# A graph attention kernel on one core: each stream of sums gets a PSUM bank of its own, and what follows the sums goes stream by stream

## The chip, the cores and the metric

The kernel runs on one core of a Trainium2 chip. The metric is the device time of one launch in microseconds. Three runs of the kernel before gave 535.06, 535.17 and 535.18; their median is 535.17 us.

## What is computed

The reference, cut to what matters (50000 nodes, 25000 edges sorted by destination, 96 features in 8 heads of 12):

```
h = relu(layernorm(x))
K, Q, V = h @ Wk + bk, h @ Wq + bq, h @ Wv + bv        # per node, 8 heads of 12
E = edge_attr @ We + be                                 # per edge
score = exp(clip(sum_in_head(K[src] * Q[dst] / sqrt(12) * E), -5, 5))
wV = segment_sum(V[src] * score, dst)                   # 96 sums per node
Z  = segment_sum(score, dst)                            # 8 sums per node
out = x + wV / (Z + 1e-6)
```

## The kernel before

**Tiles and streams.** The edges lie in 196 tiles of 128. The list is cut into two halves, the streams k = 0 and k = 1, and a pair j (0 to 97) is tile j of either stream. Since the edges are sorted, the destinations of one tile fall into a window of 384 consecutive nodes. For each pair the kernel fetches the source and destination rows of x by four indirect DMAs (POOL, L314), takes the layernorm statistics of them (DVE, L518), normalises (ACT, L336), turns the rows (PE, L403; ACT copies them out, L345), projects them (PE, L412), forms the scores and messages (DVE L565, L570, L575, L582; ACT L356; DVE L586), and sums the messages into the window by one-hot matrices (one-hots: DVE L594, ACT L364 and L368; sums: PE L453 and, for nodes shared with the tile before, L456).

**After the sums.** One stream's sums are 3 x 104 columns: S = 3 nodes to a partition, each with 96 message sums and 8 sums Z. Both streams' sums lie in one pair of PSUM banks, 6 and 7, which are used again for every pair; pair 95 (PR - 3) uses banks 0 and 1, and pair 97, the last, banks 2 and 3. The steps of pair j are `z_up` (ACT L374, Z + 1e-6 for both streams, 48 numbers to a partition), `z_inverse` (DVE L603, reciprocal of the 48), `means` (DVE L607, quotient of 576 numbers, in place in PSUM), `finish` (DVE L614, x is added, 576 numbers), and two stores of 144 KB by SP (L265). PE starts the sums of the next pair when `finish` is done: `need(pe, rows_ok, ...)` at L447.

**Order.** Nothing is planned at run time. Each engine runs an order written by hand, one iteration i after the other, and waits on semaphores. The order of DVE in one iteration is

```
times_q(i), messages(i-1), newton0, z_inverse(i-2), times_e(i), means(i-2),
newton1, finish(i-2), head_sums(i), newton2, clips(i), shifts, onehots(i),
moments(i+5), halves, spreads
```

The four small steps `newton0` to `shifts` finish the layernorm statistics of two pairs at once and run in odd iterations only; `halves` and `spreads` begin them and run in even iterations only. ACT runs, in an iteration, `z_up(i-2)`, `turn(i+2)`, `onehots1(i+1)`, `queries(i+1)`, `scores(i)`, four `relu` of pair i+3 and, in even iterations, `spread` (L324, L327). PE runs `transposes(i+2)`, `project(i+1)`, `sums(i-1)`. POOL only issues gathers, in a ring of 14 pairs, and SP fetches the rows of x for the windows (L255, five pairs ahead) and the edge attributes (L244), and stores.

**The last pair.** Its windows for both streams take messages of three tiles each. `last_sums` (L416) first writes zeros to the two banks by two matmuls with 512 columns (L422) and then adds 16 products onto them (L430). After the last store SP waits for both stores, then for `flag`, then loads a number `bad` that says whether the input needs a slow path (L278 to L283).

Of the kernel before, what the change touches and what calls it, by code (L numbers as in the profile page):

```python
# [5 lines left out]
def gnn_edge_attention(nc, x, src, dst, edge_attr, wq, bq, wk, bk, we, be, wv, bv, out):  # L6
# [8 lines left out]
    ALU = mybir.AluOpType  # L15
# [3 lines left out]
    P = 128  # L19
# [4 lines left out]
    C = D + H  # L24
# [21 lines left out]
    with ctx:  # L46
# [67 lines left out]
        left = sb("left", [P, TILES])  # L114
        zero = sb("zero", [P, 4 * P])
        fhot = [sb(f"fhot{b}", [P, FG, FN]) for b in range(2)]
# [9 lines left out]

        def acc(j):
            lo = {PR - 3: 0, PR - 1: 2 + 2 * (PR % 2)}.get(j, 6)
            return ps[:, lo:lo + 2, :].rearrange("p b (q c) -> p (b q) c", c=P)[:, 0:2 * S, 0:C]

# [88 lines left out]
        def _(sp):  # L219
# [37 lines left out]
            def store(j, k):  # L257


                if k == 0:  # L260
                    sp.wait_ge(rows_ok, j + 1)
                need(sp, stored[k], 16 * j)
                if k == 0 and j == PR - 1:
                    sp.wait_ge(stored[1], 16)
                sp.dma_start(window(out, starts.pop((j, k))), xw[:, j % XW, k, :]).then_inc(stored[k], 16)  # L265
# [6 lines left out]
            for j in range(PR):  # L272
                at(fetch, j + AHEAD)
                if j % EL == EL - 4 and (j + 11) // EL < LAPS:
                    edges((j + 11) // EL)
                store(j, 0)
                store(j, 1)
            for k in range(2):  # L278
                sp.wait_ge(stored[k], 16 * PR)

            sp.wait_ge(flag, 1)
            unfit = sp.value_load(bad[0:1, 0:1])
            with sp.If(unfit != 0):  # L283
# [36 lines left out]
        def _(act):  # L320
# [37 lines left out]
            def onehots1(j):  # L358

                if j == 0:  # L360
                    act.wait_ge(drel_ok, 1)
                if j == PR - 1:
                    return
                nc.scalar.activation(gap1[:, j % 2, :], woff[:, :], ACT.Abs,  # L364
                                     bias=ndrel[:, 2 * j + 1:2 * j + 2]).then_inc(gap1_ok, 1)
                act.wait_ge(gap1_ok, j + 1)
                need(act, acc_ok, j - 2)
                nc.scalar.activation(hot1[:, j % 3, :], gap1[:, j % 2, :], ACT.Relu, bias=1.0,  # L368
                                     scale=-1.0).then_inc(onehot1_ok, 1)

            def z_up(j):
                act.wait_ge(acc_ok, j + 1)
                need(act, zinv_ok, j)
                nc.scalar.activation(zeps[:, :, :], acc(j)[:, :, D:C], ACT.Copy, bias=1e-6).then_inc(zeps_ok, 1)  # L374

# [17 lines left out]
        def _(pe):  # L393
# [22 lines left out]
            def last_sums():  # L416

                pe.wait_ge(msg_ok, PR - 1)
                pe.wait_ge(last_ok, 1)
                lo = 2 + 2 * (PR % 2)  # L420
                for b in range(2):
                    nc.tensor.matmul(ps[:, lo + b, :], ones[:, :], zero[:, :], start=True, stop=False)  # L422
                for n in range(3):
                    if n == 2:
                        pe.wait_ge(msg_ok, PR)
                    for k in range(2):
                        for s in range(S):
                            if (k, n) == (0, 1) and s < S - 1:
                                continue
                            last = nc.tensor.matmul(acc(PR - 1)[:, S * k + s, :],  # L430
                                                    hotf[:, 3 * k + n, s * P:(s + 1) * P], msgs[:, LAST[k][n], :],
                                                    start=False, stop=n == 2 and S * k + s in (3, 2 * S - 1))
                last.then_inc(acc_ok, 1)

            def sums(j):
# [7 lines left out]
                if j == PR - 3:  # L443

                    pe.wait_ge(t_ok, PR)
                else:
                    need(pe, rows_ok, j if j < PR - 3 else j - 1)  # L447
                for k in range(2):
                    for s in range(S):
                        to = acc(j)[:, S * k + s, :]  # L450
                        goes_on = s == 0 and j > 0
                        which = hot[:, b, :] if k == 0 else hot1[:, j % 3, :]
                        last = nc.tensor.matmul(to, which[:, s * P:(s + 1) * P], msgs[:, 2 * j + k, :],  # L453
                                                start=True, stop=not goes_on)
                        if goes_on:
                            last = nc.tensor.matmul(to, carry[:, b, k, :], msgs[:, 2 * j - 2 + k, :],  # L456
                                                    start=False, stop=True)
                last.then_inc(acc_ok, 1)

# [20 lines left out]
            with pe.If(unfit != 0):  # L480
                pe.sem_inc(hot_free, 2)
                fsum = ps[0:FN, 0, 0:C]
                with pe.Fori(0, FTILES) as n:
                    pe.wait_ge(facc_free, n + 1)
                    nc.tensor.matmul(fsum, ones[:, 0:FN], zero[:, 0:C], start=True, stop=False)
                    with pe.Fori(0, TILES // (2 * FG)) as g:
                        for b in range(2):
# [5 lines left out]
                            last.then_inc(hot_free, 1)  # L493
                    nc.tensor.matmul(fsum, ones[:, 0:FN], zero[:, 0:C], start=False, stop=True).then_inc(facc_ok, 1)

        @block.vector
        def _(dve):
# [91 lines left out]
            def onehots(j):  # L589
                b = j % 2  # L590
                if j == PR - 1:
                    return
                need(dve, acc_ok, j - 1)
                V.tensor_scalar(hot[:, b, :], woff[:, :], drel[:, 2 * j:2 * j + 1], None, ALU.is_equal)  # L594
                V.tensor_copy(carry[:, b, :, 0], tail[:, 2 * j:2 * j + 2]).then_inc(onehot_ok, 1)
# [4 lines left out]

            def z_inverse(j):
                dve.wait_ge(zeps_ok, j + 1)
                V.reciprocal(zinv[:, :, :], zeps[:, :, :]).then_inc(zinv_ok, 1)  # L603

            def means(j):
                dve.wait_ge(zinv_ok, j + 1)
                V.tensor_tensor(by_head(acc(j)[:, :, 0:D]), by_head(acc(j)[:, :, 0:D]), wide(zinv[:, :, :]),  # L607
                                ALU.mult).then_inc(mean_ok, 1)

            def finish(j):  # L610
                dve.wait_ge(mean_ok, j + 1)
                dve.wait_ge(xw_in[j % XW], (j // XW + 1) * 32)
                slot = xw[:, j % XW, :, :].rearrange("p k (s d) -> p (k s) d", s=S)
                V.tensor_tensor(slot, acc(j)[:, :, 0:D], slot, ALU.add).then_inc(rows_ok, 1)  # L614
# [155 lines left out]
```

## Time and profile before

| | |
|---|---|
| median of three runs | 535.17 us |
| the profiled execution's own time | 534.31 us |
| its span in the trace | 532.4 us |
| mean granted clock of TensorE | 0.978 of full speed |
| the core's 16 DMA engines | 165 GB/s in the mean |

A profile is that of one execution. A row of a timeline gives the start of an instruction or of a run of equal ones in microseconds from the span's start, its duration, the engine, the line, what it writes and reads, and in square brackets how long the engine was idle before it and for whom. On DVE the recorded durations of neighbours overlap by some 0.08 us, so what an instruction takes away from the engine is the distance from its start to the next start. PE is the matmul, PEld the weight load, ACT ScalarE, DVE VectorE, POOL GpSimd, SPq the queue that SyncE issues DMAs from. DMA waits are given as `<-DMA`; `issue` is time in which the engine waited for nothing that the profile shows.

### The profile page before, as it was taken

To read this page: it belongs to the slowest core of one execution; us is meant where nothing else is said; L and a number is where in the kernel's file an instruction comes from. 1 tells how busy PE (TensorE), PEld (TensorE's weight loads), DVE (VectorE), ACT (ScalarE), POOL (GpSimd) and SP (SyncE) were. 2 spreads that over 40 slices of the span, in tenths; PEclk is the share of its full clock that TensorE was granted. 3 is DMA by queue.
4 is the path that set the end of the run, shared out by engine and by line. 5 is a ranking of instruction groups with operands and counts; after the bars stand their busy time and mean duration, and the time that the engine had idled before them with its cause. 6 is when DMAs were issued, how large, how long until landed. Compare 5 with 4: busy or idle time off the path is not lost.

```text
span 532.4 us, 12786 instructions
## 1 busy us (share of the span) xinstructions
PE 453.8 (85%) x3356; PEld 418.3 (79%) x3356; DVE 462.2 (87%) x1869; ACT 399.0 (75%) x1077; POOL 374.0 (70%) x403
## 2 busy tenths in 40 slices
PE   1279998988999998988988989998998898988994
PEld 0168888878988887888888878888888788887883
DVE  6558999997899998989989969999998899998784
ACT  0368888887688887888788858888888688887750
POOL 6777777777777777777777777777777777777100
PEclk9999999998899999999999979999999899999899
DMA  4633755757457567575575655665756557655422
GB/s 104 182 83 97 212 164 162 220 159 201 142 162 216 161 172 205 151 212 166 151 210 165 168 167 166 192 190 153 227 161 184 163 168 203 175 164 142 127 86 68
DMA packets 96586, 87.90 MB, mean 165 GB/s; under 512 B 39676, under 2 KB 90242, under 8 KB 96514
## 3 DMA queue, kind: packets, MB, share of 16 engines
q1 hardware_dynamic: 83106, 67.78, 43.0%
q0 software_dynamic: 12544, 19.29, 14.5%
q8 instruction: 28, 0.46, 0.4%
q14 instruction: 44, 0.36, 0.2%
q10 hardware_dynamic: 864, 0.00, 0.1%
HBM read 58.12 MB, written 28.90 MB: 163 GB/s over the span
## 4 chain that ended last, share of the span: by engine, by line
POOL 53%; issue 20%; DVE 9%; PE 8%; ACT 5%; DMA 3%; POOLq 0%; SPq 0%
POOL xs L314 27%; POOL xd L314 26%; ACT hb L336 3%; PE ps L453 3%; DMA xd<-in_x_dram,idx 3%; DVE ps L607 2%; DVE xw L614 2%; PE ps L403 1%; DVE zinv L603 1%; PE ps L412 1%; PE ps L456 1%; DVE stats L518 1%; PE ps L430 1%; ACT gap L364 1%; ACT lnv L324 0%
## 5 line engine op out<-in xcount | busy, mean ns | idle before, releaser
L314 POOL DMA_INDIRECT xs<-in_x_dram,idx x196 | 186.1, 949 | 60.7 <-issue 58.2
L314 POOL DMA_INDIRECT xd<-in_x_dram,idx x196 | 186.2, 950 | 59.8 <-issue 59.8
L453 PE MATMUL ps<-msgs,hot 128*128 128x104 f32 x1164 | 187.3, 285 | 29.9 <-DVE xw L614 25.1
L453 PEld LDWEIGHTS ps<-msgs,hot 128*128 128x128 f32 x1164 | 157.5, 197 | 42.5 <-issue 41.4
L412 PE MATMUL ps<-w_all,tT 97*128 97x96 f32 (+1 forms) x1176 | 172.5, 298 | 8.6 <-DVE msgs L586 7.5
L412 PEld LDWEIGHTS ps<-w_all,tT 97*128 97x128 f32 x1176 | 164.9, 197 | 13.1 <-issue 10.8
L345 ACT ACTIVATE tT<-ps 96x768 f32<-96x768 f32 x98 | 79.0, 806 | 49.6 <-PE ps L403 48.4
L403 PE MATMUL ps<-ident,hb 128*96 128x128 f32 x392 | 77.0, 292 | 18.4 <-ACT hb L336 13.4
L336 ACT ACTIVATE hb<-xs,nmr,rstd 128x96 f32<-128x96 f32 x196 | 79.5, 453 | 0.8 <-DVE nmr L559 0.8
L336 ACT ACTIVATE hb<-xd,nmr,rstd 128x96 f32<-128x96 f32 x196 | 79.5, 453 | 0.0
L456 PE MATMUL ps<-msgs,carry 128*128 128x104 f32 x384 | 76.2, 281 | 0.0
L614 DVE TENSOR_TENSOR xw<-ps,xw 128x576 f32<-128x576 f32 x98 | 74.2, 757 | 1.8
L607 DVE TENSOR_TENSOR ps<-ps,zinv 128x576 f32<-128x576 f32 x98 | 73.8, 753 | 0.1
L403 PEld LDWEIGHTS ps<-ident,hb 128*96 128x96 f32 x392 | 42.2, 131 | 34.8 <-ACT hb L336 29.8
L603 DVE RECIPROCAL zinv<-zeps 128x48 f32<-128x48 f32 x98 | 44.3, 452 | 21.4 <-ACT zeps L374 20.5
L518 DVE BATCH_NORM_STATS2 stats<-xs 128x6 f32<-128x96 f32 x196 | 40.5, 248 | 23.3 <-DMA xd<-in_x_dram,idx 23.2
L456 PEld LDWEIGHTS ps<-msgs,carry 128*128 128x128 f32 x384 | 60.1, 197 | 0.0
L364 ACT ACTIVATE gap<-woff,ndrel 128x384 f32<-128x384 f32 x97 | 58.5, 603 | 0.0
L403 PE MATMUL ps<-ident,ea 128*96 128x128 f32 x196 | 55.3, 282 | 0.0
L368 ACT ACTIVATE hot<-gap 128x384 f32<-128x384 f32 x97 | 50.7, 523 | 3.1
L594 DVE TENSOR_SCALAR hot<-woff,drel 128x384 f32<-128x384 f32 x97 | 42.5, 438 | 0.0
L518 DVE BATCH_NORM_STATS2 stats<-xd 128x6 f32<-128x96 f32 x196 | 39.3, 242 | 0.0
(91 smaller groups left out, 396.1 us busy)
## 6 DMA issues: line engine op xcount, KB each, us to landing
xw<-in_x_dram SPq DMA_DIRECT2D x196, 144.0 KB, 2.2
out_dram<-xw SPq DMA_DIRECT2D x196, 144.0 KB
ea<-in_edge_attr_dram SPq DMA_DIRECT2D x27, 336.0 KB
xs<-in_x_dram,idx POOLq DMA_INDIRECT x196
xd<-in_x_dram,idx POOLq DMA_INDIRECT x196
ea<-in_edge_attr_dram SPq DMA_DIRECT2D x1, 288.0 KB
erow<-in_src_dram SPq DMA_DIRECT2D x1, 49.0 KB
erow<-in_dst_dram SPq DMA_DIRECT2D x1, 49.0 KB
```

The costliest lines, as they stand in the source:

```text
L314: nc.gpsimd.indirect_dma_start(into[:, j % RING, k, :], None, x[:, :], bass.IndirectOffsetOnAxis(ap=which, axis=0),).then_inc(gathered[j % ...
L336: last = nc.scalar.activation(hb[:, j % 2, 2 * half + k, :], (xs, xd)[half][:, j % RING, k, :], ACT.Relu, bias=nmr[:, b, n:n + 1], scale=r ...
L345: nc.scalar.activation(tT[0:D, b, :, :], ps[0:D, 0:2, 0:3 * P], ACT.Copy).then_inc(t_ok, 1)
L364: nc.scalar.activation(gap1[:, j % 2, :], woff[:, :], ACT.Abs, bias=ndrel[:, 2 * j + 1:2 * j + 2]).then_inc(gap1_ok, 1)
L368: nc.scalar.activation(hot1[:, j % 3, :], gap1[:, j % 2, :], ACT.Relu, bias=1.0, scale=-1.0).then_inc(onehot1_ok, 1)
L403: last = nc.tensor.transpose(ps[0:D, k, part * P:(part + 1) * P], what, ident[:, :])
L412: last = nc.tensor.matmul(ps[:, 2 + 2 * b + k, lo:hi], tT[:, b, k, part * P:(part + 1) * P], w_all[:, lo:hi], start=True, stop=True)
L453: last = nc.tensor.matmul(to, which[:, s * P:(s + 1) * P], msgs[:, 2 * j + k, :], start=True, stop=not goes_on)
L456: last = nc.tensor.matmul(to, carry[:, b, k, :], msgs[:, 2 * j - 2 + k, :], start=False, stop=True)
L518: last = V.bn_stats(stats[:, b, 4 * (j % 2) + 2 * half + k, :], part[:, j % RING, k, :])
L607: V.tensor_tensor(by_head(acc(j)[:, :, 0:D]), by_head(acc(j)[:, :, 0:D]), wide(zinv[:, :, :]), ALU.mult).then_inc(mean_ok, 1)
L614: V.tensor_tensor(slot, acc(j)[:, :, 0:D], slot, ALU.add).then_inc(rows_ok, 1)
```

## The change

`acc(j, k)` is now the bank of one stream. Everything after the sums is done once for each stream: PE signals `acc_ok` after each stream's sums, ACT's `z_up` makes two activations of 24 numbers, DVE makes two reciprocals of 24, two quotients of 288, two additions of 288, and SP waits for each stream's rows on its own. PE waits for `finish` of the same stream only. The two streams' steps stand at different places of DVE's order. In `last_sums` the zero matmuls are gone; the first product to each bank starts it. SP reads `flag` and `bad` ahead of the waits for the last stores. The rest of the diff adapts counts, and shrinks the tensor `zero`.

```
-        def acc(j):
+        def acc(j, k):
             lo = {PR - 3: 0, PR - 1: 2 + 2 * (PR % 2)}.get(j, 6)
-            return ps[:, lo:lo + 2, :].rearrange("p b (q c) -> p (b q) c", c=P)[:, 0:2 * S, 0:C]
+            return ps[:, lo + k, 0:W].rearrange("p (q c) -> p q c", c=P)[:, :, 0:C]
...
-                if k == 0:
-                    sp.wait_ge(rows_ok, j + 1)
+                sp.wait_ge(rows_ok, 2 * j + k + 1)
...
+            sp.wait_ge(flag, 1)
+            unfit = sp.value_load(bad[0:1, 0:1])
             for k in range(2):
                 sp.wait_ge(stored[k], 16 * PR)
-
-            sp.wait_ge(flag, 1)
-            unfit = sp.value_load(bad[0:1, 0:1])
...
             def z_up(j):
-                act.wait_ge(acc_ok, j + 1)
-                need(act, zinv_ok, j)
-                nc.scalar.activation(zeps[:, :, :], acc(j)[:, :, D:C], ACT.Copy, bias=1e-6).then_inc(zeps_ok, 1)
+                for k in range(2):
+                    act.wait_ge(acc_ok, 2 * j + k + 1)
+                    need(act, zinv_ok, 2 * j + k - 1)
+                    nc.scalar.activation(zeps[:, S * k:S * k + S, :], acc(j, k)[:, :, D:C], ACT.Copy,
+                                         bias=1e-6).then_inc(zeps_ok, 1)
...
-                lo = 2 + 2 * (PR % 2)
-                for b in range(2):
-                    nc.tensor.matmul(ps[:, lo + b, :], ones[:, :], zero[:, :], start=True, stop=False)
...
-                                                    start=False, stop=n == 2 and S * k + s in (3, 2 * S - 1))
-                last.then_inc(acc_ok, 1)
+                                                    start=n == 0 and s == 0, stop=n == 2 and s == S - 1)
+                        if n == 2:
+                            last.then_inc(acc_ok, 1)
...
-                else:
-                    need(pe, rows_ok, j if j < PR - 3 else j - 1)
-                for k in range(2):
+                for k in range(2):
+                    if j != PR - 3:
+                        need(pe, rows_ok, 2 * (j if j < PR - 3 else j - 1) + k - 1)
...
-                last.then_inc(acc_ok, 1)
+                    last.then_inc(acc_ok, 1)
...
-            def z_inverse(j):
-                dve.wait_ge(zeps_ok, j + 1)
-                V.reciprocal(zinv[:, :, :], zeps[:, :, :]).then_inc(zinv_ok, 1)
...
+            def z_inverse(j, k):
+                dve.wait_ge(zeps_ok, 2 * j + k + 1)
+                V.reciprocal(zinv[:, S * k:S * k + S, :], zeps[:, S * k:S * k + S, :]).then_inc(zinv_ok, 1)
+
+            def means(j, k):
+                dve.wait_ge(zinv_ok, 2 * j + k + 1)
+                V.tensor_tensor(by_head(acc(j, k)[:, :, 0:D]), by_head(acc(j, k)[:, :, 0:D]),
+                                wide(zinv[:, S * k:S * k + S, :]), ALU.mult).then_inc(mean_ok, 1)
+
+            def finish(j, k):
+                dve.wait_ge(mean_ok, 2 * j + k + 1)
+                if k == 0:
+                    dve.wait_ge(xw_in[j % XW], (j // XW + 1) * 32)
+                slot = xw[:, j % XW, k, :].rearrange("p (s d) -> p s d", d=D)
+                V.tensor_tensor(slot, acc(j, k)[:, :, 0:D], slot, ALU.add).then_inc(rows_ok, 1)
+
+            def stream(stage, k):
+                return lambda j: stage(j, k)
 
             def work(i):
                 at(times_q, i)
                 at(messages, i - 1)
+                at(stream(z_inverse, 0), i - 2)
                 group(newton0, i + 3)
-                at(z_inverse, i - 2)
+                at(stream(means, 0), i - 2)
+                at(stream(z_inverse, 1), i - 2)
+                at(stream(finish, 0), i - 2)
                 at(times_e, i)
-                at(means, i - 2)
+                at(stream(means, 1), i - 2)
                 group(newton1, i + 3)
-                at(finish, i - 2)
+                at(stream(finish, 1), i - 2)
                 at(head_sums, i)
```

## Rows read from the trace of the kernel before

**Rows 1.** The page, busy time by engine; then the chain that ended last.

```profile
PE 453.8 (85%) x3356; PEld 418.3 (79%) x3356; DVE 462.2 (87%) x1869; ACT 399.0 (75%) x1077; POOL 374.0 (70%) x403
...
POOL 53%; issue 20%; DVE 9%; PE 8%; ACT 5%; DMA 3%; POOLq 0%; SPq 0%
```

**Rows 2.** Timeline of POOL (start us, duration us): last issue of pairs 0 and 97.

```profile
7.67 0.94 POOL L314 DMA_INDIRECT xd<-in_x_dram,idx  x1 [0.30 <-issue]
...
494.22 0.94 POOL L314 DMA_INDIRECT xd<-in_x_dram,idx  x1 [0.30 <-issue]
```

**Rows 3.** Timeline of DVE: statistics of pairs 12, 95 and 97.

```profile
72.26 0.41 DVE L518 BATCH_NORM_STATS2 stats<-xs 128x6 f32<-128x96 f32 x2
...
487.56 0.42 DVE L518 BATCH_NORM_STATS2 stats<-xs 128x6 f32<-128x96 f32 x2 [0.88 <-DMA xd<-in_x_dram,idx]
...
498.54 0.41 DVE L518 BATCH_NORM_STATS2 stats<-xs 128x6 f32<-128x96 f32 x2
```

**Rows 4.** Timeline of DVE, one even and one odd iteration.

```profile
335.95 0.45 DVE L603 RECIPROCAL zinv<-zeps 128x48 f32<-128x48 f32 x1 [0.32 <-ACT zeps L374]
...
336.54 0.75 DVE L607 TENSOR_TENSOR ps<-ps,zinv 128x576 f32<-128x576 f32 x1
337.32 0.76 DVE L614 TENSOR_TENSOR xw<-ps,xw 128x576 f32<-128x576 f32 x1
338.00 0.34 DVE L575 TENSOR_REDUCE ssum<-kqe 128x16 f32<-128x192 f32 x1
338.37 0.17 DVE L582 TENSOR_SCALAR clip<-ssum 128x16 f32<-128x16 f32 x1
...
340.95 0.45 DVE L603 RECIPROCAL zinv<-zeps 128x48 f32<-128x48 f32 x1
...
342.19 0.15 DVE L547 SCALAR_TENSOR_TENSOR nwt<-nwt,rst 128x8 f32<-128x8 f32 x1
...
343.37 0.17 DVE L582 TENSOR_SCALAR clip<-ssum 128x16 f32<-128x16 f32 x1
...
344.57 0.34 DVE L565 TENSOR_TENSOR kq<-ps,qs 128x192 f32<-128x192 f32 x1
344.83 0.35 DVE L586 TENSOR_TENSOR msgs<-ps,msgs 128x192 f32<-128x192 f32 x1
345.50 0.45 DVE L603 RECIPROCAL zinv<-zeps 128x48 f32<-128x48 f32 x1 [0.32 <-ACT zeps L374]
```

**Rows 5.** Timeline of DVE: a reciprocal seven such double iterations later.

```profile
403.07 0.45 DVE L603 RECIPROCAL zinv<-zeps 128x48 f32<-128x48 f32 x1 [0.33 <-ACT zeps L374]
```

**Rows 6.** Timeline of ACT in the stretch of rows 4.

```profile
336.62 0.81 ACT L345 ACTIVATE tT<-ps 96x768 f32<-96x768 f32 x1 [0.70 <-PE ps L403]
...
340.72 0.19 ACT L374 ACTIVATE zeps<-ps 128x48 f32<-128x48 f32 x1
```

**Rows 7.** Waits (total us, times, longest us): PE for the accumulators.

```profile
PE ps L453 <- DVE xw L614: 25.1, 53, 0.6
```

**Rows 8.** Timeline of the tail: DVE, PE and SP's queue.

```profile
509.74 0.45 DVE L603 RECIPROCAL zinv<-zeps 128x48 f32<-128x48 f32 x1 [1.04 <-ACT zeps L374]
...
517.87 0.47 PE L453 MATMUL ps<-msgs,hot 128*128 128x104 f32 x2 [0.52 <-DVE msgs L586]
...
519.74 1.90 PE L422 MATMUL ps<-zero,ones 128*128 128x512 f32 x4
...
520.60 0.36 DVE L586 TENSOR_TENSOR msgs<-ps,msgs 128x192 f32<-128x192 f32 x1 [0.28 <-ACT msgs L356]
...
521.47 3.71 PE L430 MATMUL ps<-msgs,hotf 128*128 128x104 f32 x32
...
526.76 0.76 DVE L614 TENSOR_TENSOR xw<-ps,xw 128x576 f32<-128x576 f32 x1
527.54 0.81 SPq L265 DMA_DIRECT2D out_dram<-xw  x2
```

**Rows 9.** Waits of SP's queue in the last 12 us.

```profile
SPq L281 <- DMA out_dram<-xw: 3.3, 1, 3.3
```

More of the change, by code:

```diff
@@ L114, in gnn_edge_attention @@
         left = sb("left", [P, TILES])
-        zero = sb("zero", [P, 4 * P])
+        zero = sb("zero", [P, C])
         fhot = [sb(f"fhot{b}", [P, FG, FN]) for b in range(2)]
@@ L366, in onehots1 @@
                 act.wait_ge(gap1_ok, j + 1)
-                need(act, acc_ok, j - 2)
+                need(act, acc_ok, 2 * (j - 2))
                 nc.scalar.activation(hot1[:, j % 3, :], gap1[:, j % 2, :], ACT.Relu, bias=1.0,
@@ L429, in last_sums @@
                                 continue
-                            last = nc.tensor.matmul(acc(PR - 1)[:, S * k + s, :],
+                            last = nc.tensor.matmul(acc(PR - 1, k)[:, s, :],
                                                     hotf[:, 3 * k + n, s * P:(s + 1) * P], msgs[:, LAST[k][n], :],
-                                                    start=False, stop=n == 2 and S * k + s in (3, 2 * S - 1))
-                last.then_inc(acc_ok, 1)
+                                                    start=n == 0 and s == 0, stop=n == 2 and s == S - 1)
+                        if n == 2:
+                            last.then_inc(acc_ok, 1)
             def sums(j):
@@ L445, in sums @@
                     pe.wait_ge(t_ok, PR)
-                else:
-                    need(pe, rows_ok, j if j < PR - 3 else j - 1)
                 for k in range(2):
+                    if j != PR - 3:
+                        need(pe, rows_ok, 2 * (j if j < PR - 3 else j - 1) + k - 1)
                     for s in range(S):
-                        to = acc(j)[:, S * k + s, :]
+                        to = acc(j, k)[:, s, :]
                         goes_on = s == 0 and j > 0
@@ L484, in _ @@
                     pe.wait_ge(facc_free, n + 1)
-                    nc.tensor.matmul(fsum, ones[:, 0:FN], zero[:, 0:C], start=True, stop=False)
+                    nc.tensor.matmul(fsum, ones[:, 0:FN], zero[:, :], start=True, stop=False)
                     with pe.Fori(0, TILES // (2 * FG)) as g:
@@ L493, in _ @@
                             last.then_inc(hot_free, 1)
-                    nc.tensor.matmul(fsum, ones[:, 0:FN], zero[:, 0:C], start=False, stop=True).then_inc(facc_ok, 1)
+                    nc.tensor.matmul(fsum, ones[:, 0:FN], zero[:, :], start=False, stop=True).then_inc(facc_ok, 1)
         @block.vector
@@ L592, in onehots @@
                     return
-                need(dve, acc_ok, j - 1)
+                need(dve, acc_ok, 2 * (j - 1))
                 V.tensor_scalar(hot[:, b, :], woff[:, :], drel[:, 2 * j:2 * j + 1], None, ALU.is_equal)
@@ L599, in last_onehot @@
                 return last
-            def z_inverse(j):
-                dve.wait_ge(zeps_ok, j + 1)
-                V.reciprocal(zinv[:, :, :], zeps[:, :, :]).then_inc(zinv_ok, 1)
[L605 to L614, printed above, removed]
+            def z_inverse(j, k):
[13 more added lines that the diff above has]
+                return lambda j: stage(j, k)
             def work(i):
```

## The prediction, made before the change was run

> **What bounds the kernel now.** I read the page's busy times and its chain, then the timelines of POOL and DVE, then the waits, then the tail. By busy time DVE leads (87%), PE is next (85%), but the chain that ended last is POOL for 53% and "issue", mostly the gaps between POOL's gathers, for 20% [rows 1]. POOL issues a gather, pauses 0.30 us, issues the next. From pair 0's last issue at 7.67 to pair 97's at 494.22 are 97 pairs: (494.22 - 7.67) / 97 = 5.016 us a pair [rows 2]. Nothing downstream slows it, for the ring is 14 pairs deep. So the span is gathers at 5.016 us a pair, and behind them a pipeline of eight iterations: pair 97's statistics are read at 498.54 and the last sums are added until 527.52 [rows 3, 8].
>
> DVE is the nearest rival of POOL. When it is behind the gathers, it takes 403.07 - 335.95 = 67.12 us for seven double iterations [rows 4, 5]: 9.59 us for two, 4.795 for one. That is 0.22 below POOL's 5.016, and with it DVE makes up for every late start; at 487.56 it waited 0.88 for a gather [rows 3]. In these two iterations DVE is busy but for 0.32 us at the reciprocal of 345.50, where Z comes late because ACT does the four relus first [rows 4]. The whole question is what the change does to 4.795.
>
> **The split steps, in every iteration.** Three instructions become six. Their price is the distance from start to start. With 192 elements it is 344.83 - 344.57 = 0.26. With 576 it is 338.00 - 337.32 = 0.68 for `finish`. The slope is that of about one element a nanosecond, so 288 elements take (0.68 - 0.26) / 384 x 96 + 0.26 = 0.365; I take 0.36 for the quotient and 0.375 for the addition. An instruction that needs its predecessor's result waits for the end of it: `means` to `finish` is 0.78 in the even iteration, where nothing stands between, though the recorded duration is 0.75 [rows 4]. A reciprocal of 48 lasts 0.45, and with `times_e` behind it takes 0.59 [rows 4]; with `times_e` at 0.21 to 0.26 the reciprocal itself takes 0.33 to 0.38. One of 24 is an estimate: 0.20 to 0.21 taken, 0.30 long.
>
> Even iteration, from the first reciprocal to `clips`. Before: 338.37 - 335.95 = 2.42. After: reciprocal 0 to quotient 0, adjacent and dependent, 0.30 + 0.03 = 0.33; quotient 0 0.36; reciprocal 1, addition 0 and `times_e` 0.21 + 0.375 + 0.21 = 0.80; quotient 1 before its own addition 0.36 + 0.13 = 0.49; addition 1 0.375; `head_sums` to `clips` 338.37 - 338.00 = 0.37. Sum 2.725, so +0.305.
>
> Odd iteration. Before: 343.37 - 340.95 = 2.42, of which 343.37 - 342.19 = 1.18 is `newton1` to `clips`. After: 0.33 (`newton0` now fits into this gap), 0.36, 0.80, 0.36, and 1.18 less 0.68 plus 0.375 = 0.875: sum 2.725, +0.305 again. `newton0` is no longer ahead of the reciprocal, but that began at 340.95 only because ACT's Z of 340.72 ended at 340.91 [rows 4, 6]; it can begin 0.02 earlier.
>
> Two iterations: 9.59 + 0.305 + 0.305 - 0.02 = 10.18, or 5.09 for one. This is above POOL's 5.016. **DVE becomes the bound**, and the gathers run ahead of it.
>
> The statistics of pair 97 follow from this. Pair 12 is read at 72.26 [rows 3]; DVE is behind the gathers there already, and the six iterations 2 to 7 have each lengthened by 0.30: 74.1. Then 85 iterations of 5.09 are 432.7, which gives 506.8, against 498.54. That is **+8.3**.
>
> Bounds of 5.09. From below: if splitting cost nothing, 4.795, and POOL would stay the bound. If the adjacent reciprocal cost 0.20 in place of 0.33, 5.03 to 5.04. From above: were each of the two free-standing boundaries held up by 0.12 as `means` and `finish` are, 5.3, and the span some 18 us longer; but 342.19 and 338.00 show that neighbours that don't depend on each other overlap, so I take what lies near these rows. 0.01 in this number is 0.85 us of span.
>
> What hides the rest in these iterations. ACT's second `z_up` costs some 0.1 to 0.2 and stands before `turn`, which waits 0.70 for PE in the even iteration [rows 6]; without that cover it would come onto the path of every iteration. PE's wait for the accumulators, 25.1 us in 53 waits [rows 7], nearly disappears: the first stream's sums need only addition 0, over a microsecond earlier. It is worth nothing while DVE sets the pace, since PE then waits for the relus. SP issues each store as before; the first goes earlier by the second addition, and behind it only the fetch for six pairs later waits.
>
> **The tail.** From 498.54 to the end, on DVE, ACT and PE in turn. (a) In iterations 93 and 94 the chain still goes through DVE: +0.3 each. Later DVE has idle time, 1.04 at 509.74 [rows 8] and PE's own work fills the time; the 0.52 that PE waits for messages before the sums of pair 96 (517.87) takes up most of the 0.6. Net +0.1, between -0.5 and +0.6. (b) The zero matmuls go: 521.47 - 519.74 = 1.73 off PE's path [rows 8]. What is late next are the messages of pair 97, ready at 520.96. They are wanted by the last six of 16 products, at 519.9 + 0.1 + 10 x 3.71 / 16 = 522.3, so they are not late, and the saving is whole. Were they late by a DVE delay of more than 1.3 us, (b) would shrink. (c) After the last product, at 521.47 + 3.71 = 525.18, to 527.52 it is 2.34 now. Stream 0 is complete three products earlier, 0.7 us, but DVE is then still with pair 96's second half and takes both streams nearly in a row: its reciprocal 0 can start some 0.3 before the last product ends, and from there it is 0.33 + 0.36 + 0.21 + 0.375 + 0.49 + 0.46 = 2.225 to the end of addition 1, so 1.93 after the last product. That is -0.4, between 0 and -0.8. (d) The second store's issue no longer stands behind the first: both take 0.81 after 527.54 [rows 8], so -0.4. (e) SP waits 3.3 for the stores [rows 9] and ends some 0.7 later; the flag and its load move under the 3.3: -0.3, between 0 and -0.6. Sum of the tail 0.1 - 1.73 - 0.4 - 0.4 - 0.3 = **-2.7**.
>
> **The sum.** The profiled execution: span 532.4, own time 534.31, 1.9 around it. 532.4 + 8.3 - 2.7 = 538.0, own time 539.9. The median before is 0.86 above that execution, so 540.8 us, about 1% slower. Break-even is where pair 97's statistics come 2.7 late, at 501.24: (501.24 - 74.1) / 85 = 5.025 an iteration.
>
> **Rival A: POOL stays the bound, and only the tail is felt (faster).** It holds if the iteration is at most 5.016. For it speaks that this needs only 0.075 less than I work out; that the 24-element reciprocal stands in no row; and that reciprocal 0 comes earlier in the order. Against it: DVE has 0.32 idle in two iterations, and that idle time is ACT's and not PE's, so the earlier sums don't free it. Then pair 97's statistics are at 497.6 to 498.5, the tail gives -2.7: 531.5 to 532.5 us.
>
> The step on which A hangs most is what an instruction pays for waiting on its neighbour: `means` takes 0.78 in the even iteration, with `finish` waiting behind it, and 342.19 - 340.95 - 0.59 = 0.65 in the odd one, with `newton1` behind it [rows 4]. The Trainium skill, VectorE: DVE Perf Modes, section "The DRAIN you can't avoid", holds that the next instruction never starts before the pipe is empty and that the semaphore costs nothing extra. By it the adjacent pairs would be 0.13 cheaper each, the iteration 4.95, and the result A's. The trace does not agree: neighbours' recorded durations overlap by 0.08 where there is no wait, and not where there is one.
>
> **Rival B: the same within 0.2%.** 5.02 to 5.035 an iteration: the loss in the loop and the gain in the tail cancel, 534 to 536.
>
> **Rival C: worse than forecast.** Every half pays for its predecessor's end: 5.2 an iteration or more, 85 x 0.11 = 9 us above the forecast, 550. The orders with an instruction between speak against it.
>
> **Rival D: the tail does not do what it says.** PE could wait for pair 97's messages; then (b) is lost and the time is 542.5.
>
> **How the numbers follow.** A measurement tells 0.2%, about 1.1 us, from no change. The forecast with D 0.66, C 0.06, B 0.06, A 0.22. Faster 0.22, same 0.06, slower 0.72. The predicted time is the forecast's, 540.8; its own range is 537.5 (5.05) to 545.5 (5.145). A holds over 0.2, so the range goes down into it, to 532.0.
>
> **What would show it.** Right: DVE busy above 92% of the span; reciprocals of equal parity 10.1 to 10.3 us apart over the middle; no DVE waits for gathers after 100 us; statistics of pair 97 near 507, while POOL's last issue stays at 494; PE's wait for `finish` under 5 us; the last products begin as soon as pair 96's sums end; 25 to 27 us from pair 97's statistics to the last addition. Wrong: gather waits that go on to the end (A), start-to-start distances of the halves of 0.45 and more (C), or PE idle ahead of the last six products (D).

## The result: 0.6% faster where 1% slower was forecast

The changed kernel took 531.15 us in the median of nine runs (529.81 to 535.03), the kernel before 535.18 in nine runs beside them (533.80 to 536.97). The ratio is 0.9938, 95% interval 0.9913 to 0.9963. Twelve more runs of the changed kernel gave 532.1 us and a ratio of 0.9964 (0.9944 to 0.9985). So the change is worth 2 to 4 us. The forecast was 540.8 us, and 531.15 lies outside its range of 532.0 to 545.5; the repeat's 532.1 lies at its very edge.

The profiled execution of the changed kernel is the longest of the nine: own time 535.03, span 533.2. Its rows are read for durations and distances; for the sum I use the profile of the repeat, own time 532.44, span 530.6, near its median.

The page of the changed kernel, busy times and the chain that ended last:

```profile
PE 429.3 (81%) x3352; PEld 407.2 (76%) x3352; DVE 483.9 (91%) x2163; ACT 403.9 (76%) x1175; POOL 375.9 (70%) x403
...
DVE 61%; ACT 17%; issue 14%; POOL 3%; PE 3%; DMA 1%; ACTq 0%; SPq 0%
```

Against [rows 1] the chain has turned over, from POOL's 53% to DVE's 61% with ACT's 17%. That part of the forecast came: DVE, in a loop with ACT, sets the pace, and DVE waits for no gather after 100 us, where the kernel before waited 14.0 us in 16 waits. PE's 25.1 us of waiting for the accumulators [rows 7] are gone; it waits for the relus instead (85.0 us, before 13.4). But the pace is not the 5.09 us an iteration that was forecast. The timeline of DVE in the changed kernel, one even and one odd iteration:

```profile
370.66 0.30 DVE L603 RECIPROCAL zinv<-zeps 128x24 f32<-128x24 f32 x1
371.00 0.47 DVE L607 TENSOR_TENSOR ps<-ps,zinv 128x288 f32<-128x288 f32 x1
371.37 0.29 DVE L603 RECIPROCAL zinv<-zeps 128x24 f32<-128x24 f32 x1
371.58 0.40 DVE L615 TENSOR_TENSOR xw<-ps,xw 128x288 f32<-128x288 f32 x1
371.89 0.35 DVE L570 TENSOR_TENSOR kqe<-ps,kq 128x192 f32<-128x192 f32 x1
372.16 0.46 DVE L607 TENSOR_TENSOR ps<-ps,zinv 128x288 f32<-128x288 f32 x1
372.65 0.46 DVE L615 TENSOR_TENSOR xw<-ps,xw 128x288 f32<-128x288 f32 x1
...
373.40 0.18 DVE L582 TENSOR_SCALAR clip<-ssum 128x16 f32<-128x16 f32 x1
...
375.95 0.30 DVE L603 RECIPROCAL zinv<-zeps 128x24 f32<-128x24 f32 x1 [0.15 <-ACT zeps L373]
...
378.69 0.17 DVE L582 TENSOR_SCALAR clip<-ssum 128x16 f32<-128x16 f32 x1
...
380.66 0.30 DVE L603 RECIPROCAL zinv<-zeps 128x24 f32<-128x24 f32 x1
```

The even iteration is as forecast, the odd one is not. From the first reciprocal to the clip step: 373.40 - 370.66 = 2.74 and 378.69 - 375.95 = 2.74, forecast 2.725 twice. From clip to the next reciprocal, even: 2.55, before 2.58 [rows 4], taken as 2.56. Odd: 380.66 - 378.69 = **1.97**, where it was 345.50 - 343.37 = 2.13 [rows 4] and was taken over unchanged. Two iterations take 10.00 us, not 10.18. (The four distances of the forecast, 2.725 + 2.56 + 2.725 + 2.13, make 10.14; the other 0.04 is discussed at the end.)

The table shows where the time lies, in us from the start of the span, all from the timelines. The iterations are the 85 between the statistics of pairs 12 and 97.

| kernel | two iterations, median | pair 12 read | pair 97 read | last addition ends | span ends |
|---|---|---|---|---|---|
| before | 9.6 when behind | 72.26 | 498.54 | 527.52 | 532.4 |
| forecast | 10.18 | 74.1 | 506.8 | about 533.8 | 538.0 |
| changed, profiled | 10.02 | 76.89 | 504.31 | 530.96 | 533.2 |
| changed, repeat | 10.01 | 76.23 | 501.70 | 528.37 | 530.6 |

### The profile page after: what moved, and what is told of

The parts are those of the page before. It is cut to its first block, busy times and chain, and to the rows that moved or that the text cites. A ratio compares the mean times of both kernels' runs of the same rounds, so it can differ in the third digit from the quotient of the medians.

```text
span 533.2 us, 13364 instructions
## 1 busy us (share of the span) xinstructions
PE 429.3 (81%) x3352; PEld 407.2 (76%) x3352; DVE 483.9 (91%) x2163; ACT 403.9 (76%) x1175; POOL 375.9 (70%) x403
## 4 chain that ended last, share of the span: by engine, by line
DVE 61%; ACT 17%; issue 14%; POOL 3%; PE 3%; DMA 1%; ACTq 0%; SPq 0%
DVE xw L615 14%; ACT hb L334 11%; DVE zinv L603 11%; DVE ps L607 8%; DVE stats L518 6%; DVE ssum L575 5%; DVE kqe L570 5%; DVE hot L594 3%; DVE clip L582 3%; ACT lnv L322 3%; ACT zeps L373 2%; POOL xs L312 1%; DVE dvar L535 1%; POOL xd L312 1%; PE ps L412 1%
## 5 line engine op out<-in xcount | busy, mean ns | idle before, releaser
L312 POOL DMA_INDIRECT xd<-in_x_dram,idx x196 | 188.4, 961 | 59.8 <-issue 59.8
L453 PE MATMUL ps<-msgs,hot 128*128 128x104 f32 x1164 | 183.4, 280 | 0.1
L453 PEld LDWEIGHTS ps<-msgs,hot 128*128 128x128 f32 x1164 | 157.6, 193 | 1.4 <-DVE msgs L586 0.3
L607 DVE TENSOR_TENSOR ps<-ps,zinv 128x288 f32<-128x288 f32 x196 | 90.3, 461 | 2.5
L615 DVE TENSOR_TENSOR xw<-ps,xw 128x288 f32<-128x288 f32 x196 | 83.4, 426 | 1.8
L456 PE MATMUL ps<-msgs,carry 128*128 128x104 f32 x384 | 74.2, 275 | 0.0
L603 DVE RECIPROCAL zinv<-zeps 128x24 f32<-128x24 f32 x196 | 58.3, 297 | 16.2 <-ACT zeps L373 12.7
L456 PEld LDWEIGHTS ps<-msgs,carry 128*128 128x128 f32 x384 | 58.3, 192 | 0.0
L354 ACT ACTIVATE msgs<-clip 128x16 f32<-128x16 f32 x98 | 21.1, 216 | 34.9 <-DVE clip L582 33.9
```

The lines of the kernel that those rows point to most:

```text
L312: nc.gpsimd.indirect_dma_start(into[:, j % RING, k, :], None, x[:, :], bass.IndirectOffsetOnAxis(ap=which, axis=0),).then_inc(gathered[j % ...
L603: V.reciprocal(zinv[:, S * k:S * k + S, :], zeps[:, S * k:S * k + S, :]).then_inc(zinv_ok, 1)
L607: V.tensor_tensor(by_head(acc(j, k)[:, :, 0:D]), by_head(acc(j, k)[:, :, 0:D]), wide(zinv[:, S * k:S * k + S, :]), ALU.mult).then_inc(mean ...
L615: V.tensor_tensor(slot, acc(j, k)[:, :, 0:D], slot, ALU.add).then_inc(rows_ok, 1)
```

## The experiments

**The changed kernel once more.**

> The changed kernel once more, for the profile of an execution near its median; the one profiled so far took 535.03 us, the longest of nine, and its second and fourth gathered pairs landed late. If the late start of that execution is what sets it apart: 531 us, the statistics of pair 97 at 501 to 502 us instead of 504.3, two iterations 10.0 us apart as before. If it is the pace of the iterations that varies: two iterations 9.95 us or less apart.

Measured: 532.1 us, ratio 0.9964 (0.9944 to 0.9985). Pair 97 is read at 501.70 and two iterations take 10.01 us, as in the first profile, so the typical iteration is 5.0 us in either. The first profile is longer because 85 iterations took 427.4 us instead of 425.5: up to pair 50 or so two iterations mostly take 10.10 us in it and only then 10.01, and what lengthens that stretch was not found. Its POOL issued the last gather at 496.39, in the repeat at 494.83. The late start was not what sets it apart: the repeat has it too. I had expected the other way round.

**Each half of PE's and ACT's earlier start, alone and together.** Three kernels, each the changed kernel with waits put back. The first lets Z of stream 0 wait for both streams' sums:

```
-                    act.wait_ge(acc_ok, 2 * j + k + 1)
+                    act.wait_ge(acc_ok, 2 * j + (2 if j < PR - 1 else k + 1))
```

> One wait put back: ACT's Z of stream 0 waits for both streams' sums, in all pairs but the last. Theory 1: the odd iteration became 0.16 us shorter than forecast because Z no longer waits for PE's last sums behind ACT's relus. PE starts earlier now anyway, so where its sums end well ahead of the relus this wait costs nothing, and the gain came from the earlier start of PE and not from the earlier signal: two iterations 10.0 us, time as the changed kernel. Theory 2: the earlier signal itself is the gain: two iterations 10.16 us, and 0.08 x 85 = 6.8 us longer, 538 us. Theory 3: the waits have no part in it and the halves are cheaper than forecast: 10.0 us as well, but then the distance from reciprocal to the clip step would be below 2.70 us in the changed kernel.

The second lets PE's sums of stream 0 wait for both additions:

```
-                        need(pe, rows_ok, 2 * (j if j < PR - 3 else j - 1) + k - 1)
+                        need(pe, rows_ok, 2 * (j if j < PR - 3 else j - 1))
```

> The changed kernel with PE's sums of stream 0 waiting for both streams' additions, as before the change; every other step is as in the changed kernel. Theory 1, as it stands after the first runs: the forecast of 10.18 us for two iterations missed 0.16 because in the kernel before PE's sums ended at the same moment as ACT's relus, so that Z waited 0.12 for either; in the changed kernel PE begins its sums half a microsecond earlier and Z follows the relus at once. With PE held back to the second addition the sums end late again: two iterations 10.15 us or more, 0.075 x 85 = 6 us above the changed kernel, 537 to 539 us. Rival: ACT's order alone makes the distance, PE has no part in it: 10.0 us, no change in time.

The third has both edits:

> The changed kernel with both waits put back at once: PE's sums of stream 0 wait for both additions, and ACT's Z waits for both streams' sums. Each alone left two iterations at 10.00 us. In the kernel before Z starts 0.04 us after the last sums in every odd iteration, in the changed kernel 0.87 after them, with PE late alone 0.09 ahead of their end. If the forecast's missing 0.16 us is this wait of Z for PE, relieved by either edit alone: with both back Z starts behind the sums again, two iterations 10.12 to 10.25 us, 6 to 10 us above the changed kernel, 537 to 541 us. If it is not this wait: 10.00 us again.

Measured: Z late 532.9 us (ratio 0.9965, 0.9941 to 0.9989), two iterations 9.99. PE late 532.83 us (0.9948, 0.9931 to 0.9966), two iterations 10.00. Both 538.8 us (1.0071, 1.0043 to 1.0099), two iterations 10.135, pair 97 read at 508.54. The six runs of this last kernel fall into two groups, three at 537.0 to 537.2 and three at 540.4 to 540.7 us; the profile is of one of the upper group, and why there are two was not found. Even the lower group is clearly above the 532.1 of the changed kernel.

So my first theory, that PE's earlier start alone made the difference, fell: with PE late nothing changed. The timelines show why. First the kernel before, PE and ACT at the end of an odd iteration: the first of PE's sums (L453), which wait for the joined addition, the last relus (L336), the last of PE's sums and Z (L374):

```profile
343.22 0.44 PE L453 MATMUL ps<-msgs,hot 128*128 128x104 f32 x2 [0.55 <-DVE xw L614]
344.41 0.81 ACT L336 ACTIVATE hb<-xd,nmr,rstd 128x96 f32<-128x96 f32 x2
344.61 0.61 PE L453 MATMUL ps<-msgs,hot 128*128 128x104 f32 x4
345.26 0.21 ACT L374 ACTIVATE zeps<-ps 128x48 f32<-128x48 f32 x1
```

The changed kernel, the same instructions, two Z at once:

```profile
377.53 0.39 PE L453 MATMUL ps<-msgs,hot 128*128 128x104 f32 x2
378.98 0.61 PE L453 MATMUL ps<-msgs,hot 128*128 128x104 f32 x4
379.74 0.81 ACT L334 ACTIVATE hb<-xd,nmr,rstd 128x96 f32<-128x96 f32 x2
380.46 0.24 ACT L373 ACTIVATE zeps<-ps 128x24 f32<-128x24 f32 x2
```

With PE late:

```profile
376.89 0.81 ACT L334 ACTIVATE hb<-xd,nmr,rstd 128x96 f32<-128x96 f32 x2
377.09 0.61 PE L453 MATMUL ps<-msgs,hot 128*128 128x104 f32 x4
377.60 0.32 ACT L373 ACTIVATE zeps<-ps 128x24 f32<-128x24 f32 x2
```

With both late:

```profile
372.42 0.81 ACT L334 ACTIVATE hb<-xd,nmr,rstd 128x96 f32<-128x96 f32 x2
372.63 0.61 PE L453 MATMUL ps<-msgs,hot 128*128 128x104 f32 x4
373.27 0.27 ACT L373 ACTIVATE zeps<-ps 128x24 f32<-128x24 f32 x2
```

Before, PE's sums end at 344.61 + 0.61 = 345.22, and Z starts 0.04 after them and 0.85 after the start of the last two relus. In the changed kernel PE is done at 379.59, Z starts 0.87 later and 0.72 behind the relus' start. With PE late its sums end at 377.70, after Z has started, for Z needs only the first stream's. With both edits the picture is the one of before, 0.04 and 0.85, and from clip to the next reciprocal it is 373.50 - 371.38 = 2.12 again. The ends of matmuls are modelled in a profile, so the 0.04 alone would show little; the four kernels side by side do. Without a late PE Z starts 0.72 behind the relus' start, so before the change 0.13 of its delay was PE's: PE's sums had waited 0.55 for the joined addition and ended together with the relus, and I had read the wait as ACT's alone. Either of two independent parts of the change removes it; taking away both brings it back with +0.13 in two iterations. Such a cause is not found by undoing one part at a time.

The third kernel's 538.8 us lie inside the forecast's range. Its profile's span is 8.3 us above the repeat's: 5.9 come in the 85 iterations (431.4 against 425.5), 0.9 before them, and 1.5 behind pair 97's statistics.

**The loop's split alone.** The changed kernel with the zero matmuls and the late flag put back:

```
+                for b in range(2):
+                    nc.tensor.matmul(ps[:, lo + b, :], ones[:, :], zero[:, :], start=True, stop=False)
...
-            sp.wait_ge(flag, 1)
-            unfit = sp.value_load(bad[0:1, 0:1])
             for k in range(2):
                 sp.wait_ge(stored[k], 16 * PR)
+            sp.wait_ge(flag, 1)
+            unfit = sp.value_load(bad[0:1, 0:1])
```

> The changed kernel with the two zero matmuls and the late read of the flag put back, so that of the change only the split by stream is left. If the tail's steps add up as they were worked out: 1.73 + 0.3 above the changed kernel, 533.2 us. If the products of the last pair wait for messages anyway, only 0.3 above it. If the flag's read was worth more than 0.3 us, up to 534.

Measured: 534.92 us, ratio 1.0017 (0.9993 to 1.0040): the split by stream alone is worth nothing that can be told from zero. That is 2.8 above the changed kernel measured beside it, more than the 2.0 expected; the runs of either kernel spread over 4 to 5 us, so I don't read the rest. In its profile the last addition ends at 527.78 and the span at 530.3, so 2.52 us after it, against 4.88 before and 2.23 in the repeat of the changed kernel: by these three profiles the flag is worth 0.29, and the split stores 2.4. The forecast had 0.4 for the stores. From pair 97's statistics (499.60) to the last addition's end it is 28.18 us here and 26.67 in the repeat, so the zero matmuls cost 1.51 in this pair of kernels.

**Zero matmuls and flag, each alone, on the kernel before.** The zero matmuls are left out and the first product to each bank starts it:

```
-                for b in range(2):
-                    nc.tensor.matmul(ps[:, lo + b, :], ones[:, :], zero[:, :], start=True, stop=False)
...
-                                                    start=False, stop=n == 2 and S * k + s in (3, 2 * S - 1))
+                                                    start=n == 0 and S * k + s in (0, 4), stop=n == 2 and S * k + s in (3, 2 * S - 1))
```

> The kernel before without the zero matmuls; the first product to each bank starts it. If their 1.73 us lie on the path and pair 97's messages are ready for the last products: from pair 97's statistics to the last addition's end 27.3 us instead of 28.98, time 1.7 us less, 533.3. If the messages are late: 0.5 or less.

Measured: 532.39 us, ratio 0.9964 (0.9941 to 0.9986). Pair 97 is read at 499.37 and the last addition ends at 526.62: 27.25 us instead of 28.98, 1.73 less, as worked out from [rows 8]. That the profile meets 1.73 so closely is luck in part, since the other pair of kernels gives 1.51. This edit alone gives most of what the whole change gives.

The flag is read ahead of the waits for the stores, nothing else:

```
+            sp.wait_ge(flag, 1)
+            unfit = sp.value_load(bad[0:1, 0:1])
             for k in range(2):
                 sp.wait_ge(stored[k], 16 * PR)
-
-            sp.wait_ge(flag, 1)
-            unfit = sp.value_load(bad[0:1, 0:1])
```

> The kernel before with the flag read ahead of the waits for the last stores, nothing else. From the last addition's end to the span's end it was 4.88 us before and 2.24 in the changed kernel, 2.52 with the flag late and the stores by stream. If the read costs 0.3: 4.6 here, and 0.3 us less in time, which can hardly be told. If the 4.88 was an accident of one execution (a trickle of data until 531.5 after the stores' bulk had ended at 529.5): 2.9 or so here. If the two stores issued together are what makes it long: 4.6.

Measured: 535.31 us, ratio 0.9990 (0.9974 to 1.0007), no change that can be told. From the last addition's end (527.89) to the span's end (532.7) are 4.8 us. So the 4.88 of before was no accident, and the read of the flag is not what filled it: here it is worth 0.07, not 0.29.

**The last two stores together.** The changed kernel, with SP waiting for both additions before the last pair's stores:

```
-                sp.wait_ge(rows_ok, 2 * j + k + 1)
+                sp.wait_ge(rows_ok, 2 * j + (k + 1 if j < PR - 1 else 2))
```

> The changed kernel, but SP waits for both streams' additions of the last pair before it issues either of its two stores. From the end of the last addition to the end of the span it was 4.88 us in the kernel before and 2.24 in the changed one, and 0.28 of that is the flag. If two stores issued back to back are what makes the end long: 4.5 us and 2.3 us more time, 534 us. If only the place of the second issue counts, as was forecast: 2.7 us, 0.4 more time.

Measured: 533.83 us, ratio 0.9978 (0.9956 to 1.0001), 1.7 above the 532.1 of the changed kernel's repeat. The profile is clearer than the time: the last addition ends at 530.59 and the span at 535.2, 4.6 us, against 2.24. SP's waits for the stores at the end, here and then in the changed kernel:

```profile
SPq L280 <- DMA out_dram<-xw: 2.9, 1, 2.9
```

```profile
SPq L280 <- DMA out_dram<-xw: 1.1, 1, 1.1
```

What the DMA engines do meanwhile, in the kernel before (stretch, its length, busy times of the engines, granted clock, DMA share and GB/s):

```profile
528.00:529.00 1.00, 0.00 (x0) 0.00 (x0) 0.00 (x0) 0.00 (x0) 0.00 (x0) 1.00 0.62 197
529.00:530.00 1.00, 0.00 (x0) 0.00 (x0) 0.00 (x0) 0.00 (x0) 0.00 (x0) 0.90 0.33 105
530.00:531.00 1.00, 0.00 (x0) 0.00 (x0) 0.00 (x0) 0.00 (x0) 0.00 (x0) 0.50 0.06 15
```

and in the changed one:

```profile
531.50:532.00 0.50, 0.00 (x0) 0.00 (x0) 0.00 (x0) 0.00 (x0) 0.00 (x0) 1.00 0.32 108
532.00:532.50 0.50, 0.00 (x0) 0.00 (x0) 0.00 (x0) 0.00 (x0) 0.00 (x0) 1.00 0.69 220
532.50:533.20 0.70, 0.00 (x0) 0.00 (x0) 0.00 (x0) 0.00 (x0) 0.00 (x0) 1.00 0.00 0
```

Before, the bulk of both stores is through at 530, and then at most 15 GB/s trickle for over a microsecond, for which SP waits. In the changed kernel the last store ends at full rate. In all five kernels whose last two stores are issued back to back SP waits 2.9 to 3.6 us at the end; in the other four, too, the bulk ends first and at most 21 GB/s follow. In the nine where the two additions end 0.9 us apart the wait is 1.1 to 1.4 us. So it is the joint issue that makes the end long; what makes the last packets late was not found.

**One more DVE instruction in every iteration**, in the changed kernel and in the kernel before. It sets an unused tensor to zero:

```
                 at(onehots, i)
+                if 0 <= i < PR:
+                    V.memset(idle[:, 0:192], 0.0)
```

> The changed kernel with one more instruction on DVE in every iteration, which sets 192 numbers of an unused tensor to zero, 0.15 to 0.2 us from start to start. If DVE is the bound of the changed kernel's iterations: 85 to 98 times as much on the span, 13 to 18 us, 545 to 550 us. If POOL is the bound: no change.

> The same additional instruction in the kernel before. If POOL sets its pace and DVE, at 4.8 us when it is behind, only follows: 4.8 + 0.15 to 0.2 is just below 5.016, so the span grows by what the tail's eight iterations and a lost reserve cost, 1 to 4 us. If DVE is the bound there too: 13 to 18 us as in the changed kernel.

Measured: the changed kernel goes to 540.58 us (four runs, ratio 1.0085 to the kernel before, 1.0052 to 1.0118), 8.5 above the repeat's 532.1 (the spans of the two profiles are 7.4 apart); the kernel before stays, 534.53 us (0.9987, 0.9972 to 1.0003), where I had expected 1 to 4 us more. In its profile DVE waits for gathers for 7.4 us after 100 us, where it was 14.0, so most of the instruction's time seems to come out of this reserve. So a DVE instruction costs time in the one and not in the other: DVE's loop is the bound of the changed kernel's iterations, and POOL is that of the kernel before. My size was off: the instruction takes 0.11 to 0.13 from start to start (372.16 to 372.27 and 376.76 to 376.89 us in its profile), not 0.15 to 0.2, and two iterations go from 10.01 to 10.13, by one instruction and not by two. In the odd iteration the way from clip to the next reciprocal leads over ACT's relus, and DVE has time to spare beside it.

**The tail's part without the loop's.** The kernel before in all pairs but the last; the last pair by stream, without zero matmuls, flag early. Against the changed kernel, from DVE's order (the rest of the edit joins the two streams again in the other pairs):

```
             def stream(stage, k):
-                return lambda j: stage(j, k)
+                return lambda j: stage(j, k) if j == PR - 1 else None
+
+            def whole(stage):
+                return lambda j: stage(j, None) if j < PR - 1 else None
...
                 group(newton0, i + 3)
+                at(whole(z_inverse), i - 2)
                 at(stream(means, 0), i - 2)
```

> The kernel before with one quotient, one addition, one reciprocal for both streams in every pair but the last; the last pair goes by stream, without zero matmuls, with the flag read early. If DVE is the bound in the changed kernel's iterations and the loop's split gives nothing: DVE takes 4.8 us an iteration when it is behind, statistics of pair 97 at 497.6 to 499 us, and the whole tail gain, so 2 to 3 us below the changed kernel: 528 to 530 us. If POOL is the bound in both: the same as the changed kernel within 0.5 us.

Measured: **529.78 us**, ratio 0.9905 (0.9881 to 0.9929), faster than both kernels. The chain of its profile (own time 528.25):

```profile
POOL 57%; issue 20%; DVE 8%; PE 6%; ACT 4%; DMA 3%; POOLq 0%; SPq 0%; ACTq 0%
```

POOL is the bound again, and DVE waits for gathers for 13.8 us after 100 us; pair 97 is read at 497.25, 26.70 us before the last addition's end, as far as in the changed kernel (26.67), and the span ends 2.55 later. So the whole gain of the tail is there without the loop's split. By the times the split in the loop costs 2.3 us (532.1 against 529.78; the intervals of the two ratios don't meet). The profiles can't say it more finely: pair 97 is read at 501.70 in the changed kernel and at 499.60 with the loop's split alone, but from 497.25 to 500.94 in the six kernels without it.

The same with the last two pairs by stream (`j >= PR - 2` in place of `j == PR - 1`):

> The version that beat both kernels, with the last two pairs by stream instead of the last one. If pair 96's joined quotient and addition stand in the way of pair 97's first stream: up to 0.4 us less, 529.4 us. If DVE is free ahead of the last sums: no change, 529.8.

Measured: 529.96 us, ratio 0.9901 (0.9880 to 0.9921): no change, and 26.69 us from pair 97's statistics to the last addition's end against 26.70. DVE is free enough ahead of the last sums.

## Why the prediction was wrong, step by step

The sum of the forecast against the repeat of the changed kernel, from the table: span 538.0 against 530.6, so 7.4 too much. Of this, 5.1 lie ahead of pair 97's statistics (7.2 too much in the 85 iterations, 2.1 too little before them), 0.3 between these and the last addition, 2.0 behind it. The rest of the way from 540.8 to 531.15 is no step of the working: 0.9 was added because the profiled execution of before lay below its median, and the repeat's profile lies 1.3 above 531.15.

- **What bounds, and that it turns over: right.** DVE waits for no gather after 100 us, its chain is 61%, and one more instruction on DVE costs time only in the changed kernel. POOL's pace is no constant, though. Without waiting for anything it took 4.996 to 5.025 us a pair behind pair 13 in the kernels with an iteration of 5.0, and 5.05 in the two with 5.07, where the last gather was issued at 497.88 and 498.27. With one more DVE instruction gathers of 1.08 us instead of 0.94 recur every 10.13 us, at one place of DVE's order, and from pair 60 on each pair is read 11.0 us after its last issue. So the difference of 5.00 and 5.016 is no measure of how much room DVE has.
- **The price of the split steps: right.** 2.74 and 2.74 against 2.725. The estimated reciprocal of 24 took 0.21 and lasted 0.30 (371.37 to 371.58), quotient 0 0.37, addition 0 0.31 (371.58 to 371.89). A quotient takes 371.37 - 371.00 = 0.37 with an independent reciprocal behind it and 372.65 - 372.16 = 0.49 with its own addition. The rule weighed in rival A is in the Trainium skill, VectorE: DVE Perf Modes, section "The DRAIN you can't avoid": between eight copies a semaphore cost nothing extra. The same section adds that a next instruction that is not held starts earlier, and the prediction left this out; with it the 0.37 fits. Whether the 0.12 of the dependent neighbour is the semaphore's or the data's no run here tells; that it is paid, all profiles of the changed kernel show.
- **"That idle time is ACT's and not PE's, so the earlier sums don't free it": this is the step that failed**, and with it the sentence that PE's vanished wait for the accumulators "is worth nothing while DVE sets the pace". They stood against rival A and inside the 10.18. The distance from clip to the next reciprocal in the odd iteration fell from 2.13 to 1.97, because before the change PE's last sums, late by their 0.55 for the addition, held Z for 0.13 beyond the relus, and the change took PE out in two ways. The 85 iterations took 425.5 us instead of the 432.7 forecast, **7.2 us** less. Both edits put back give 431.4, so 5.9 of the 7.2 are shown to be this wait. The 1.3 left are near what the base was too high by: the sum starts from 9.59, the mean of seven double iterations, but takes apart one that lasts 345.50 - 335.95 = 9.55, and 0.04 x 85 / 2 = 1.7 us. The row of waits named ACT; the end of PE's sums, 0.04 ahead of Z, was in the same timeline and went unweighed.
- **A bound that was off.** For an adjacent reciprocal at 0.20 in place of 0.33 the prediction gives 5.03 to 5.04 an iteration. By its own terms an even iteration saves 0.13, an odd one 0.03 (`newton0` no longer fits into the gap), so 5.01, just inside rival A's condition. It changed nothing here: the reciprocal came to 371.00 - 370.66 = 0.34.
- **The start: 74.1 forecast, 76.23 measured, 2.1 too little.** In the changed kernel the statistics of pair 3 come 3 us later than in the kernel before. The first row is the kernel before:

```profile
25.66 0.42 DVE L518 BATCH_NORM_STATS2 stats<-xs 128x6 f32<-128x96 f32 x2 [4.42 <-DMA xd<-in_x_dram,idx]
```

  and this is the changed one:

```profile
28.65 0.42 DVE L518 BATCH_NORM_STATS2 stats<-xs 128x6 f32<-128x96 f32 x2 [5.86 <-DMA xd<-in_x_dram,idx]
```

  The split is not needed for it: the kernel with the loop's split alone has these statistics at 25.63, reads pair 12 at 74.47, near the forecast's 74.1, and pair 97 at 499.60, and the kernel before with one DVE instruction more has them at 28.84. What the profiles with the late start share is one long gather by POOL in pair 1, first in the kernel before and then in the repeat of the changed one:

```profile
12.65 0.95 POOL L314 DMA_INDIRECT xd<-in_x_dram,idx  x1 [0.30 <-issue]
```

```profile
12.78 2.06 POOL L312 DMA_INDIRECT xd<-in_x_dram,idx  x1 [0.30 <-issue]
```

  This gather lasts 2.06 to 2.08 us in eight of the nine late profiles (the ninth has one of 1.43 at 11.56) and no more than 0.98 in the five early ones. In the repeat pair 3's last gather is then issued 1.3 us later than in the kernel before, and its data are read 4.9 instead of 3.0 us after that. What makes the gather long was not found. An iteration of 5.0 makes up for none of the delay: in the repeat pair 97 is 425.5 us behind pair 12, in the split-only kernel 425.1.
- **The tail.** (a) to (c) together: 28.98 became 26.67, so -2.3, forecast -2.0 (+0.1, -1.73, -0.4). The zero matmuls' 1.73 came out as 1.73 in one pair of kernels and 1.51 in the other; the last products start as soon as pair 96's sums end, and pair 97's messages are there 1.5 us after that, while the ten products ahead take 10 x 3.74 / 16 = 2.3 us. Rows of the changed kernel that answer to [rows 8]:

```profile
525.26 3.74 PE L428 MATMUL ps<-msgs,hotf 128*128 128x104 f32 x32
...
526.43 0.36 DVE L586 TENSOR_TENSOR msgs<-ps,msgs 128x192 f32<-128x192 f32 x1 [0.28 <-ACT msgs L354]
...
530.50 0.46 DVE L615 TENSOR_TENSOR xw<-ps,xw 128x288 f32<-128x288 f32 x1
```

  From 525.26 + 3.74 = 529.00 to 530.96 are 1.96 us, forecast 1.93, before 2.34. (e) the flag, forecast 0.3: 0.29 between two profiles of the split kernels, 0.07 in the kernel before. **(d) the stores: forecast -0.4, measured -2.4** (4.88 to 2.52 in the split-only kernel). The mechanism was named wrongly: not the place of the second issue, but that two stores together leave a slow remainder.
- **Rival A** gave 531.5 to 532.5 us, which is where the time came out, but its condition, POOL as the bound, is not what happened. The iteration came to 5.00 with DVE behind the gathers from the start, some 7 us after each pair's last issue from pair 12 to pair 97; and the tail gave more than A had. That the time met A's number is luck.
- **The chances.** 0.72 stood on a single distance of 0.075 us between 5.09 and 5.016, multiplied by 85. Its bounds were taken for the instructions that the change adds, and not for the waits that it takes away. Of the signs, the last products' start, the 25 to 27 us of the tail (26.65) and the missing waits for gathers and for `finish` came as named; DVE at 91%, reciprocals 10.0 us apart and pair 97 at 501.7 to 504.3 did not.

## What to carry to other kernels

Where two engines release a third within some hundredths of a microsecond, the row of waits names one of them. Look up the end of the other before you call the wait the first one's; a change that speeds up the second then gains or gains nothing by hundredths, and with 85 repetitions these are microseconds. Splitting steps is worth it where their latency is on the path, in the last pair (529.78 us), and not in a loop that an engine near its limit must carry.

## What the runs showed of the hardware

After two stores of 144 KB issued back to back by one queue SP waited 2.9 to 3.6 us, over a microsecond of it while at most 21 GB/s were moved; where the additions ahead of them ended 0.9 us apart it waited 1.1 to 1.4 us. An instruction on ACT whose waits were over early started 0.72 us after the start of its predecessors, which last 0.81; one released by PE just as they ended started 0.85 after it. And the gathers that POOL issues, usually 0.94 us with 0.30 between them, lasted 1.08 or, once in a run, 2.06 us in some profiles without POOL waiting for anything.
